# Partial sums and most of the residual moved into adding stores, with new buffer places and a new order of the first loads

## The diff under test

1. A phase's product that others need is no longer loaded, combined on VectorE and stored. ScalarE copies it out of PSUM into a ring buffer (with the sign turned for phases 0 and 1), and GpSimd stores it with an adding DMA (`accum_op=add`) onto the partial in memory. Phase 1 stores its product to two tensors, phase 4 adds its one to two.
2. For the blocks of phases 2, 3 and 5, the residual is copied from x to the result within memory, and the masked product is added to it there by an adding store; the last phase's blocks are added on VectorE as before.
3. Buffers get other places in SBUF; two small ones get a fixed width.
4. At the start SyncE waits until the second weight tile has landed before it issues its further loads, and VectorE splits the third weight tile before it adds x of unit 1.
5. The count and the selection of clusters come two steps later.

```diff
 USES = [
-    [("keep", None, "m5")],
-    [("keep", None, "m2")],
-    [("done", "m5", None), ("sub", "m2", "n")],
-    [("done", "m2", None), ("sub", "m5", "k")],
-    [("add", "k", "k"), ("add", "n", "n")],
-    [("done", "k", None)],
-    [("done", "n", None)],
+    [("keep", None, ("k",))],
+    [("keep", None, ("q", "n"))],
+    [("done", "k", ()), ("onto", None, ("n",))],
+    [("done", "q", ()), ("onto", None, ("k",))],
+    [("onto", None, ("k", "n"))],
+    [("done", "k", ())],
+    [("done", "n", ())],
 ]
+TAKEN = (2, 3)
+IN_MEMORY = (2, 3, 5)
...
-ANY_AT, COUNT_AT, SEL_AT = SCORED[-1] + 18, SCORED[-1] + 21, SCORED[-1] + 22
+ANY_AT, COUNT_AT, SEL_AT = SCORED[-1] + 18, SCORED[-1] + 23, SCORED[-1] + 24
...
+        agg_b = sb("agg_b", [P, B], F32)
+        query_sel = sb("query_sel", [P, B], F32)
+        ones = sb("ones", [P, P], F32)
+        cluster_id = sb("cluster_id", [P, 16], F32)
+        row_total = sb("row_total", [P, ROWS // 2], F32)
         w_hi = sb("w_hi", [P, W_RING, HALF], F32R)
...
             def load_fin(f):
...
                 a, e = columns_of(f)
+                if DONE[f // UNITS] in IN_MEMORY:
+                    sp.dma_start(out[batch_of(f), :, a:e], x[batch_of(f), :, a:e]).then_inc(fin_in[slot], 16)
+                    return
                 sp.dma_start(fin[:, slot, :], x[batch_of(f), :, a:e]).then_inc(fin_in[slot], 16)
...
             load_first(sp, 0)
+            wait_raw(sp, (0, 1, 0))
             load_w(0, 3)
...
             def store_partials(n):
                 for i, (how, of, to) in enumerate(USES[n // UNITS]):
...
+                    slot = PLAN[n, i][0]
+                    for name in to:
                         pool.wait_ge(kept, n + 1)
+                        if how == "keep":
+                            nc.gpsimd.dma_start(partial[name][n % UNITS, :, :], c_buf[:, slot, :]).then_inc(c_out[slot], 16)
+                        else:
+                            wait_in_memory(pool, name, n)
+                            nc.gpsimd.dma_start(partial[name][n % UNITS, :, :], c_buf[:, slot, :],
+                                                accum_op=ALU.add).then_inc(c_out[slot], 16)
...
             def store_fin(f):
...
                 pool.wait_ge(fin_ready, f + 1)
+                if DONE[f // UNITS] in IN_MEMORY:
+                    pool.wait_ge(fin_in[slot], landed(f, FIN_RING))
+                    nc.gpsimd.dma_start(out[batch_of(f), :, a:e], fin[:, slot, :], accum_op=ALU.add).then_inc(fin_out[slot], 16)
+                    return
                 nc.gpsimd.dma_start(out[batch_of(f), :, a:e], fin[:, slot, :]).then_inc(fin_out[slot], 16)
...
-            def keep(n):
-                slot, loads, stores, before = PLAN[n, 0]
+            def take_out(n):
+                i = len(USES[n // UNITS]) - 1
                 act.wait_ge(z_made, n + 1)
+                if i == 1:
+                    act.wait_ge(block_ready, place(n) + 1)
...
-                if stores > 1:
-                    act.wait_ge(c_out[slot], 16 * (stores - 1))
-                nc.scalar.copy(two(c_buf[:, slot, :]), z_of(n)[:, :, :]).then_inc(kept, 1)
+                wait_c_free(act, n, i)
+                to = two(c_buf[:, PLAN[n, i][0], :])
+                if n < EARLY:
+                    nc.scalar.mul(to, z_of(n)[:, :, :], -1.0).then_inc(kept, 1)
+                else:
+                    nc.scalar.copy(to, z_of(n)[:, :, :]).then_inc(kept, 1)
...
                 dve.wait_ge(mask_ready, 2 if f < UNITS else 4)
+                if DONE[f // UNITS] in IN_MEMORY:
...
+                    nc.vector.scalar_tensor_tensor(out=fin[:, slot, :], in0=temp[:, f % 2, :],
+                                                   scalar=query_sel[:, b:b + 1], in1=row_mask[:, a:e], op0=ALU.mult,
+                                                   op1=ALU.mult).then_inc(fin_ready, 1)
+                    return
...
             def add_residual(f):
                 slot = f % FIN_RING
+                if DONE[f // UNITS] in IN_MEMORY:
+                    return
...
             split_w(0, 0)
             split_w(0, 1)
+            split_w(0, 2)
             add_first_x(1, 0)
-            split_w(0, 2)
             split_first_x(1, 0)
```

More of the change, by code:

```diff
@@ L235, in c_plan @@
             loads[slot] += of is not None
-            stores[slot] += to is not None
+            stores[slot] += len(to)
             plan[n, i] = (slot, loads[slot], stores[slot], before)
@@ L306, in adaln_ffn_kernel @@
         row_mask = sb("row_mask", [P, H], U8)
[L307 to L311, removed]
         onehot = sb("onehot", [P, HALF], BF16)
[L313 to L316, removed]
         def sb_early(name, shape, dt):
@@ L326, in adaln_ffn_kernel @@
         wk = sb_early("wk", [P, P, K], F32)
-        packed = sb_early("packed", [P, sum(width for _, width in small_columns(P, B, K))], F32)
+        packed = sb_early("packed", [P, 320], F32)
         att_bc = sb_early("att_bc", [P, B * K], F32)
         agg_w = sb_early("agg_w", [P, AGG_RING, P], F32)
-        h1 = sb_early("h1", [P, B], F32)
-        h2 = sb_early("h2", [P, B], F32)
-        att_small = sb_early("att_small", [B, 4 + 2 * K], F32)
         att_diag = sb_early("att_diag", [B, B * K], F32)
@@ L340, in adaln_ffn_kernel @@
         any_hit = sb_early("any_hit", [P, 4, NC], F32)
+        ident = sb_early("ident", [P, P], F32)
+        h1 = sb_early("h1", [P, B], F32)
+        h2 = sb_early("h2", [P, B], F32)
+        att_small = sb_early("att_small", [B, 32], F32)
         row_max = sb_early("row_max", [P, 4], F32)
@@ L344, in adaln_ffn_kernel @@
         exp_inv = sb_early("exp_inv", [P, 4], F32)
-        ident = sb_early("ident", [P, P], F32)
         early.close()
@@ L352, in adaln_ffn_kernel @@
         w_raw_late = sb("w_raw_late", [P, RAW_RING - RAW_EARLY, HALF], F32)
+        sel_bc = sb("sel_bc", [P, P], BF16)
+        any_both = sb("any_both", [P, 2, NC], F32)
+        row_part = sb("row_part", [P, ROWS], F32)
+        row_turned = sb("row_turned", [ROWS // 2, P], F32)
         cut, at = {}, 0
@@ L376, in adaln_ffn_kernel @@
         partial = {name: nc.dram_tensor(f"partial_{name}", [UNITS, P, HALF], F32, kind="Internal").ap()
-                   for name in ("m5", "m2", "n", "k")}
+                   for name in ("q", "n", "k")}
         agg_dram = nc.dram_tensor("agg_all", [B, P, 2 * P], F32, kind="Internal").ap()
@@ L410, in adaln_ffn_kernel @@
         kept = sem("kept")
-        sum_ready = sem("sum_ready")
         block_ready = sem("block_ready")
@@ L522, in wait_w_used, with wait_in_memory, wait_c_free @@
                 engine.wait_ge(z_made, UNITS * (ph + 1))
-        def stored(n, i):
-            return sum(1 for m, j in PLAN if m >= EARLY and (m, j) <= (n, i) and USES[m // UNITS][j][2] is not None)
+        def wait_in_memory(engine, name, n):
+            m, j = next((UNITS * ph + n % UNITS, j) for ph in reversed(range(n // UNITS))
+                        for j, use in enumerate(USES[ph]) if name in use[2])
+            engine.wait_ge(c_out[PLAN[m, j][0]], 16 * PLAN[m, j][2])
+        def wait_c_free(engine, n, i):
+            slot, loads, stores, before = PLAN[n, i]
+            if before is None:
+                if n >= EARLY:
+                    engine.wait_ge(x_lo_ready, x_count(EARLY - 2 + slot % 2))
+                return
+            m, j = before
+            if USES[m // UNITS][j][0] == "done":
+                engine.wait_ge(z_lo_ready, place(m) + 1)
+            else:
+                engine.wait_ge(c_out[slot], 16 * PLAN[m, j][2])
         def wait_z_free(engine, who):
@@ L539, in wait_z_free @@
                 uses = USES[before // UNITS]
-                if uses[-1][0] == "keep":
-                    engine.wait_ge(kept, before + 1)
-                elif uses[-1][0] == "done":
+                if uses[-1][0] == "done":
                     engine.wait_ge(block_ready, place(before) + 1)
                 else:
-                    engine.wait_ge(sum_ready, stored(before, len(uses) - 1))
+                    engine.wait_ge(kept, before + 1)
         def z_of(who):
@@ L640, in load_partials @@
                 for i, (how, of, to) in enumerate(USES[n // UNITS]):
[L641 to L654, removed]
+                    if of is not None:
+                        slot = PLAN[n, i][0]
+                        wait_c_free(sp, n, i)
+                        wait_in_memory(sp, of, n)
+                        sp.dma_start(c_buf[:, slot, :], partial[of][n % UNITS, :, :]).then_inc(c_in[slot], 16)
             def load_agg(f):
@@ L683, in _ @@
             load_first(sp, 0)
+            wait_raw(sp, (0, 1, 0))
             load_w(0, 3)
             load_second_x(0)
-            sp.dma_start(packed[:, :], small_in).then_inc(small_in_done, 16)
+            sp.dma_start(packed[:, 0:small_in.shape[1]], small_in).then_inc(small_in_done, 16)
             load_w(0, 4)
@@ L746, in store_partials @@
```

(44 more changed lines are left out.)

## The program it belongs to

```python
# x: (32, 128, 2048) f32; L0_ffn_weight: (2048, 2048); 64 centroids
def cond(x, embedding, W0, b0, W1, b1, W2, b2, weight, bias_k):
    h = gelu(embedding @ W0 + b0)
    h = gelu(h @ W1 + b1)
    att = softmax(h @ W2 + b2)
    agg_w = einsum('bk,koi->boi', att, weight[..., 0])     # one 128x128 matrix per batch
    agg_b = att @ bias_k
    return einsum('boi,bih->boh', agg_w, x) + agg_b[:, :, None]

def ffn(input, weight, bias, centroids, assignments):
    x = input.reshape(-1, 2048)
    dots = softmax(x @ centroids.T / 0.1)
    hits = dots > 0.01
    query_sel = any(hits, axis=1)
    row_sel = any(hits, axis=0)[assignments]
    dense = x @ weight.T + bias
    return where(query_sel[:, None] & row_sel[None, :], dense, 0)

out = x + ffn(cond(x, ...), ...)
```

## The kernel as it stood

| what | before |
|---|---|
| median of 3 runs | 1400.23 us |
| the profiled execution's own time | 1401.19 us |
| its span in the profile | 1399.4 us |
| PE busy (matmul) | 1391.1 us, 99% |
| DVE (VectorE) busy | 1081.9 us, 77% |
| ACT (ScalarE) busy | 390.2 us, 28% |
| one DVE addition of a partial (128 x 1024, line 983) | 1218 ns, x95 |
| one DVE addition of the residual (line 1027) | 1225 ns, x63 |
| one ACT copy out of PSUM or SBUF (128 x 1024, line 840) | 1053 ns |
| HBM read / written | 281.70 MB / 88.09 MB |
| DMA queues: hardware (SyncE), software (GpSimd) | 57.2% and 15.5% of 16 engines' span |
| landing of a store `out<-fin` of 512 KB (GpSimd's queue), median | 5.0 us |

### Profiler output for the unedited kernel

How to read it: one execution, slowest core, us unless ns; L and a number is a source line. 1 busy time by engine, 2 the same in 40 slices (tenths; PEclk the granted TensorE clock), 3 DMA queues, 4 the chain that set the end, 5 groups by cost and what they waited for, 6 DMA issues and landing times.

```text
span 1399.4 us, 16238 instructions
## 1 busy us (share of the span) xinstructions
PE 1391.1 (99%) x6218; PEld 1150.7 (82%) x6218; DVE 1081.9 (77%) x1081; ACT 390.2 (28%) x479; POOL 86.6 (6%) x171
## 2 busy tenths in 40 slices
PE   8999999999999999999999999999999999999998
PEld 7888888888888788888888888888888888888887
DVE  6777778577765978988888997455678898897777
ACT  6346534554323112122112121010211122211111
POOL 0000000000000100000100001100000000000000
PEclk9999999999999999999999999999999999999999
DMA  8439554765538779988889988899977785777542
GB/s 305 166 138 349 205 188 141 288 227 196 179 132 293 267 278 351 335 329 285 310 290 335 370 319 331 280 346 390 346 287 266 289 321 209 285 268 278 210 140 82
DMA packets 113452, 370.87 MB, mean 265 GB/s; under 512 B 12624, under 2 KB 25312, under 8 KB 113376
## 3 DMA queue, kind: packets, MB, share of 16 engines
q1 hardware_dynamic: 89760, 285.16, 57.2%
q0 software_dynamic: 22896, 83.37, 15.5%
q10 hardware_dynamic: 720, 1.31, 0.3%
HBM read 281.70 MB, written 88.09 MB: 264 GB/s over the span
## 4 chain that ended last, share of the span: by engine, by line
PE 93%; DMA 3%; DVE 2%; issue 1%; ACT 0%; ACTq 0%; SPq 0%; DVEq 0%
PE z_ps L1403 81%; PE e_ps L1332 6%; PE e_ps L1295 4%; DMA w_raw<-in_w 2%; DMA partial_n<-c_buf 1%; DMA x_raw<-in_xT 1%; DVE c_buf L983 1%; PE e_ps L1319 0%; PE e_ps L1311 0%; DVE temp L1005 0%; DVE z_lo L992 0%; DVE temp L1011 0%; DVE x_lo L959 0%; DVE temp L1019 0%; DVE w_raw L966 0%
## 5 line engine op out<-in xcount | busy, mean ns | idle before, releaser
L1403 PE MATMUL z_ps<-w_hi,x_hi 128*128 128x512 f32 (+1 forms) x1800 | 557.0, 390 | 2.1 <-ACT w_hi L815 1.4
L1403 PE MATMUL z_ps<-w_lo,x_hi 128*128 128x512 f32 (+1 forms) x1800 | 555.2, 389 | 1.3 <-DVE w_lo L971 1.3
L1403 PE MATMUL z_ps<-w_hi,x_lo 128*128 128x512 f32 (+1 forms) x1800 | 554.6, 388 | 0.0
L1403 PEld LDWEIGHTS z_ps<-w_lo,x_hi 128*128 128x128 f32 x1800 | 337.6, 188 | 72.3 <-DVE w_lo L971 2.6
L1403 PEld LDWEIGHTS z_ps<-w_hi,x_lo 128*128 128x128 f32 x1800 | 337.9, 188 | 70.2
L1403 PEld LDWEIGHTS z_ps<-w_hi,x_hi 128*128 128x128 f32 x1800 | 335.9, 188 | 72.1 <-issue 3.5
L801 ACT CAST x_hi<-x_raw 128x1024 fp32r<-128x1024 f32 x80 | 84.2, 1052 | 611.7 <-PE z_ps L1403 583.1
L983 DVE TENSOR_TENSOR c_buf<-c_buf,z_ps 128x1024 f32<-128x1024 f32 x95 | 114.4, 1218 | 84.0 <-PE z_ps L1403 83.1
L1011 DVE TENSOR_TENSOR temp<-temp,e_ps 128x1024 f32<-128x1024 f32 x63 | 76.8, 1218 | 76.0 <-PE e_ps L1332 75.6
L959 DVE TENSOR_TENSOR x_lo<-x_raw,x_hi 128x1024 fp32r<-128x1024 f32 x80 | 97.5, 1218 | 3.4 <-ACT x_hi L801 3.3
L1089 DVE TENSOR_TENSOR dx<-x_raw,dx 128x1024 fp32r<-128x1024 f32 x64 | 78.0, 1220 | 28.1 <-ACT dx L854 28.1
(11 more groups left out here) (123 smaller groups left out, 811.6 us busy)
## 6 DMA issues: line engine op xcount, KB each, us to landing
x_raw<-in_xT SPq DMA_DIRECT2D x188, 512.0 KB, 6.6
w_raw<-in_w SPq DMA_DIRECT2D x75, 512.0 KB, 6.4
c_buf<-partial_m SPq DMA_DIRECT2D x64, 512.0 KB, 5.4
fin<-in_x SPq DMA_DIRECT2D x64, 512.0 KB, 5.3
out<-fin POOLq DMA_DIRECT2D x63, 512.0 KB, 5.0
partial_m<-c_buf POOLq DMA_DIRECT2D x32, 512.0 KB, 3.5
w_raw<-in_w_rows SPq DMA_DIRECT2D x32, 512.0 KB, 5.9
partial_n<-c_buf POOLq DMA_DIRECT2D x32, 512.0 KB, 6.8
```

The lines of the kernel that those rows point to most:

```text
L1403: last = nc.tensor.matmul(piece_z(c) if n == LAST else z_of(n)[:, c, :], xt[:, s, kt * P:(kt + 1) * P], wt[:, j % W_RING, cols], start=(kt ...
```

## Forecast, written ahead of the run

TensorE was taken to bound the kernel wherever the change acts. The middle counted 0 and the start 1 us less: 1400.2 - 1 = 1399.2 us, stated as 1399.3 us, range 1397.3 to 1411.

## On the chip

New time over old: 1.0044, so close to no change.

The changed kernel takes a median of 1406.48 us (1404.75 to 1407.84, 6 runs), the kernel before 1400.17 us (1399.9 to 1400.97, 6 runs). The ratio is 1.0044 with a 95% interval of 1.0033 to 1.0054, that is 6.2 us more (4.6 to 7.6 us). The profiled execution is the longest of the six: 1407.84 us, span 1406.1 us.

What follows compares the result with a forecast made beforehand.

Steps and rivals of the forecast that it cites:

- VectorE's 137 us are worth nothing: Whole kernel: VectorE loses 64 combinations and 48 residual additions, about 137 us, none on the path since no matmul waited for them.
- The sum in the middle is 0: Phases 2 to 4: TensorE is busy throughout and its matmuls stay the same in number and size, so 0 us change.
- The lead of the loads of x: Phases 2 and 3: loads of x run five units ahead, named beside the danger of a DMA share of about 0.99.
- The factor of two: Phases 2 and 3: an adding store estimated as two transfers, giving 8.25 per unit for 7.25, a share of about 0.99.
- The rival: Phases 2 and 3: DMA demand 1.03, SyncE waits longer, x and weights late; 12 us longer, about 1411 us; slower 0.33.
- The start: Kernel start: TensorE's 1.3 us wait for the third weight tile goes, part of another 1.4 us too; 1 us net gain.

## Review

### Why the prediction was wrong

**The main cause.** 1399.3 us was forecast, 0.9 us less than before; 1406.48 us was measured. The 6 us come from the adding in the 48 stores of results: the same kernel with these stores plain, which leaves the residual out of three of the four blocks but moves the same bytes, took 1399.95 us, as before the change. An adding store took the DMA engines 2.07 times as long as a plain one. At the turn from phase 3 to phase 4, where two weight tiles and two blocks of x are loaded per unit, the engines were full already before the change (a share of 1.01 from 780 to 830 us). With the adding stores on top, a weight tile that was asked for at 809.10 us, no later than before (809.43 us), took 14.73 us to land, where it took 7.8 us with plain stores. VectorE stood 10.13 us for it, the last units' product tiles were not freed, and TensorE stood 5.05 us and then ran 12 matmuls at a lower clock (2.45 us more).

The load alone isn't enough. SyncE issues in order, and behind its wait for a place in the result ring nine transfers left in a bunch at 781.59 to 789.9 us. With the same adding stores, the same DMA load and the residual's copies allowed three blocks further ahead, so that the first three of the nine left 11.5 us earlier, the kernel took 1400.11 us and the tile landed after 8.4 us. With the residual of phase 3 alone back on VectorE it took 1400.57 us. So in the changed kernel the loss needs both the adding stores' cost and the bunch. The wait that makes the bunch isn't due to the adding: it was 7.6 us behind an adding store and 8.4 us behind a plain one.

**"VectorE's 137 us are worth nothing": right.** VectorE's busy time fell by 126 us (it has 112 operations fewer; in a row they start 1.13 us apart, as at 831.09 and 832.22 us, though each is shown with 1.22 us), ScalarE's rose by 44 us, and TensorE, busy before and after, gained nothing from it. With the partial sums alone in memory, 64 combinations fewer, the kernel took 1399.77 us, 0.9998 of the time before.

**"The sum in the middle is 0": wrong, and this is the step that failed.** The forecast put nothing for the DMA load, on one observation: phase 4 had run at a DMA share of 0.99 without a stall, so a share of 0.99 in phases 2 and 3 would do. The share itself was well estimated. Counting an adding store as two transfers gave about 0.99, a mean over both phases, and 0.94 to 0.95 was measured over most of phases 2 and 3, and 1.03 to 1.06 in slices of 10 us from 770 to 820 us, near the turn to phase 4. But the mean hid the turn, where the share was 0.95 to 1.03 before anything was added (0.95 from 750 to 790 us, 1.01 from 780 to 830 us), and a share says only how busy the engines are, not how late one load lands. Phase 4 was no model for it: it stores no results, so there is no copy at the result ring with weights bunched behind it. The lead of the loads of x, five units, didn't help either, since the late tile was a weight, asked for 14.8 us before VectorE began on it. What the zero should have held is the 7.5 us of this one place.

A small slip in the sum: it gives 1399.2 us, and the forecast says 1399.3 us.

The factor of two came out: 2.07 times by the changed kernel, and by the same sum 2.05 times with only the 48 results added (83.37 MB at 20.4%) and 2.0 times with only the 64 partial sums added (91.76 MB at 23.3%). On ReduceScatter, a collective that adds within its transfers, the Trainium skill ("Collectives: The Full Stack", section "The bandwidth ceiling: the fold count and why AG ≠ RS ≠ AR") says that it is slower than the copying AllGather not for the cycles of the add but because the add reads two sources, with a measured ratio of 1.93. The factor of this case's stores is near that; no run here shows whether a second read is its reason.

**The rival: right in kind, wrong in shape.** It said that the adding stores would overload the engines, that SyncE would stand longer at the result ring and that weights would come late, 12 us over 390 us of phases 2 and 3, 1411 us. Weights did land late and SyncE's in-order wait had a part. But the loss isn't a share of the stretch: it is one stall of 5.05 us and its clock, and the same DMA load with the copies further ahead cost nothing (1400.11 us). Nor did the adding make SyncE stand much longer: 415.5 us in all at the ring, and 404.6 us with plain stores. Slower by over 0.2% was given 0.33, too little for a load that stood at the edge.

**The start: right in kind, not settled in size.** One microsecond was forecast. TensorE's idle time in the first 50 us fell by 1.8 us in the changed kernel and by 1.4 us with the new order of the first loads alone, in the time 0.7 us with an interval from 2.1 us less to 0.6 us more.

**What was not foreseen and is small:** TensorE waits 0.8 us once for ScalarE's copy ahead of the mask's product. It is in each kernel with the partial sums in memory.

**What stays open:** the new buffer places, and the later steps of the count and the selection, were not tried alone. The kernels that have them and lack the stall took 1399.77 to 1400.57 us, and their intervals reach from 1.7 us less to 1.5 us more than before, so no more than that is in them. Why the critical tile took 14.73 us, whether by its place among the bunched loads or behind the adding stores, was read from single traces only. And the bunch isn't the whole story: in the kernel before, with only the residual moved into memory, the loss was there (1405.2 us) although SyncE stood at the ring for only 6.8 us from 760 to 800 us. No run took the adding stores of phase 2 or 5 alone away, so it isn't shown that phase 3 is the only place where fewer would do.

### What to carry to other kernels

Moving a sum from an engine into an adding store doubled that store's cost to the DMA engines here; it is worth it only where the freed engine is on the path. Before adding such load, look at the stretch where the DMA share is highest and not at the mean of a phase: here 1.01 before the change, at the turn to the next phase's weights. Then look at what an in-order issuing engine lets go in one bunch behind a wait. Such a bunch can be split without touching the load, here by giving the copy semaphores of its own, since a copy within memory needs no place in the SBUF ring.

### What the runs showed of the hardware

- An adding store (SBUF to memory, f32, 512 KB, rows of 4 KB) takes 2.0 to 2.07 times the DMA engines' time of a plain one; the hardware queue, with 48 copies within memory or with none, cost 0.201% of the span per MB.
- A store of results landed, in the median from 600 to 800 us, after 11.0 us in the changed kernel (adding), 9.7 us in the same kernel with plain stores, and 6.4 us in the kernel before (plain).
- A full share of the DMA engines is not a stall: with the residual's copies allowed three blocks further ahead, mean shares of 0.95 to 1.05 in the stretches from 440 to 830 us went by with TensorE idle for only the 0.84 us at the mask.
- A stall of 5.05 us of TensorE was followed by 12 matmuls at a lower granted clock, which cost another 2.45 us: half of the stall again. With the residual alone in memory TensorE stood 2.9 us in the same place and the granted clock stayed at 1.00.
